# Nineteen rounds of five weight lanes, and nine token tiles that stay in SBUF

**Trace summary.** The page is one execution under the profiler, slowest core; times in us unless marked ns, Lnnn a source line. Parts: engine busy times, 40 slices in busy tenths (PEclk is TensorE's granted clock), DMA queues, the critical chain, the costliest instruction groups (busy, mean ns, idle before and its releaser), DMA issues.

```text
span 2511.5 us, 30297 instructions; the slowest of 8 cores (2460.5 to 2511.5 us)
## 1 busy us (share of the span) xinstructions
PE 1730.5 (69%) x9563; PEld 843.0 (34%) x9739; DVE 893.5 (36%) x1599; ACT 518.6 (21%) x846; POOL 801.6 (32%) x836
## 2 busy tenths in 40 slices
PE   2979758587887858822474879869597788789200
PEld 1434324243443324411222434334243344344100
DVE  4564212121222212248657665212122222222355
ACT  5101112121222212212335201112122222222000
POOL 0001325354554534410000101336264465465000
PEclk9989979788999979965685899989798899899655
DMA  8976989999999998069794999999999899981598
GB/s 231 142 132 113 193 187 190 191 202 198 194 189 215 206 182 199 27 211 307 220 153 82 161 124 159 220 214 211 220 221 218 221 200 188 228 214 31 197 316 298
DMA packets 139754, 477.29 MB, mean 190 GB/s; under 512 B 63557, under 2 KB 63685, under 8 KB 121170
## 3 DMA queue, kind: packets, MB, share of 16 engines
q0 software_dynamic: 104400, 349.49, 71.9%
q1 hardware_dynamic: 33026, 117.45, 13.7%
q10 hardware_dynamic: 2176, 8.39, 1.1%
HBM read 1344.41 MB, written 167.77 MB: 602 GB/s over the span
## 4 chain that ended last, share of the span: by engine, by line
PE 36%; DMA 29%; DVE 12%; another core or an unknown queue 11%; issue 7%; ACT 2%; POOL 1%; DVEq 0%; ACTq 0%; SPq 0%; POOLq 0%
DMA x_sb<-wch,idxwi 13%; PE pa L364 8%; DMA x_sb<-xs_d 8%; PE pa L375 7%; PE pb L348 6%; DMA wT<-wch,idxwi 5%; PE pb L300 4%; DVE x_sb L884 4%; PE pa L282 2%; PE pa L270 2%; DMA xfm<-wch,idxwi 2%; PE pb L325 2%; DMA xln_d<-xln 1%; PE pb L334 1%
## 5 line engine op out<-in xcount | busy, mean ns | idle before, releaser
L857 DVE COPY hfm<-pb 128x512 bf16<-128x512 bf16 x192 | 81.6, 425 | 827.9 <-PE pb L334 579.8
L364 PE MATMUL pa<-wT,xgT 128*128 128x512 bf16 x766 | 208.2, 420 | 130.9 <-DMA wT<-wch,idxwi 119.6
L993 ACT COPY x_sb<-pb 128x512 f32<-128x512 f32 x256 | 146.5, 587 | 485.7 <-PE pb L348 369.4
L1003 ACT ACTIVATE sG<-pa 128x512 bf16<-128x512 f32 x192 | 115.1, 600 | 511.2 <-PE pa L364 420.9
L348 PE MATMUL pb<-wT,hfm 128*128 128x512 bf16 x768 | 188.3, 389 | 33.8 <-DVE hfm L857 23.6
L884 DVE SCALAR_TENSOR_TENSOR x_sb<-wT,w4a,x_sb 128x1024 f32<-128x1024 f32 x128 | 164.4, 1284 | 124.2 <-DMA x_sb<-xs_d 113.4
L1086 POOL DMA_INDIRECT xln<-xln_d,rowi x64 | 66.0, 1031 | 444.6 <-issue 154.4
L872 DVE TENSOR_TENSOR sG<-pa,sG 128x512 bf16<-128x512 f32 x192 | 132.2, 689 | 211.8 <-remote 102.5
L849 DVE COPY xgT<-pb 128x1024 bf16<-128x1024 bf16 x192 | 132.6, 690 | 166.5 <-remote 72.9
L375 PE MATMUL pa<-wT,xgT 128*128 128x512 bf16 x768 | 185.2, 385 | 0.0
L364 PE MATMUL pa<-x_sb,xgT 128*128 128x512 bf16 x512 | 134.4, 410 | 63.3 <-DMA x_sb<-wch,idxwi 50.3
(11 more groups left out here) (207 smaller groups left out, 2367.9 us busy)
## 6 DMA issues: line engine op xcount, KB each, us to landing
wT<-pout_d SPq DMA_DIRECT2D x32, 2048.0 KB, 10.4
wcache<-wch POOLq DMA_DIRECT2D x32, 1024.0 KB, 64.7
xs_d<-x_sb SPq DMA_DIRECT2D x32, 512.0 KB, 30.5
x_sb<-xs_d SPq DMA_DIRECT2D x32, 512.0 KB, 12.0
x_sb<-x ACTq DMA_DIRECT2D x8, 1024.0 KB, 17.2
wT<-wsh POOLq DMA_DIRECT2D x4, 2048.0 KB, 16.7
y<-x_sb SPq DMA_DIRECT2D x16, 512.0 KB, 14.0
xln_d<-xln SPq DMA_DIRECT2D x22, 256.0 KB, 3.0
```

The lines of the kernel that those rows point to most:

```text
L364: i_ = te.matmul(pGU[k % 2][:, 0:512], xT[:, 128 * kk:128 * (kk + 1)], wL[b][:, 512 * kk:512 * (kk + 1)], start=(kk == 0), stop=(kk == KC ...
L993: s.copy(out=mixsc[q][:, 512 * h2:512 * (h2 + 1)], in_=pD[h2][:, 0:512]).then_inc(S["sp_ev"], 1)
```

**Starting point.**

| what | us |
|---|---|
| median of three runs | 2514.45 (2495.37 to 2528.22) |
| the profiled execution, its own time | 2513.07 |
| its span, slowest core (6) | 2511.5 |
| span of the other cores | 2460.5 to 2505.0 |
| busy PE, DVE, POOL, ACT | 1730.5, 893.5, 801.6, 518.6 |

**Reference program.**

```python
x = x + 0.5 * ffn(layernorm(x))
x = x + attention(layernorm(x))       # causal, one head of 128
x = x + 0.5 * ffn(layernorm(x))       # same weights again

def ffn(h):                           # h: 2048 x 1024
    # router: 32 experts in 4 groups, the best 4 experts of the best 2 groups,
    # weights w from sigmoid scores, normalised and scaled by 2.5
    mixed = sum over the 4 chosen experts e of
            w[e] * (silu(h @ gate[e].T) * (h @ up[e].T)) @ down[e].T   # inner width 512
    shared = (silu(h @ sg.T) * (h @ su.T)) @ sd.T                      # inner width 1024
    return mixed + shared
```

**Change tried.** There are 95 slots in five lanes of 19, not 96 in six of 16. The lanes lie over wT1, wT0, x tiles 0 to 5, wT2 and the transposed tokens. Only token tiles 0 to 6 are stored and read back; tiles 7 to 15 stay in x_sb. The result buffers of the sparse stage are five, three of them in other places. The shared expert is computed in two halves of its inner width: the first half for all tokens, then the second, each half with its own down product, so that x is added to twice; the store of x runs beside the second half. Eight of the copies to wcache are issued at slots 80 to 94 of the first sparse stage and no longer after the merge.

```diff
@@ -26,11 +26,12 @@
 KC = H // 128
 IC = I // 128
 NSUB = NTW // 128
-NSCHED = (4 * T) // 128 + 32
-NL = 6
+NSCHED = (4 * T + 32 * 127) // 128
+NL = 5
 PL = NSCHED // NL
-XB = 6
-MX = 6
+XB = 5
+MX = 5
+NX = 7
 WCOL = ((0, 8192), (8192, 12288))
 
 SEM_NAMES = (
@@ -39,7 +40,7 @@
     "rt_mm", "rt_sg", "rt_sel", "rt_rk", "rt_ab", "rt_r", "rt_row",
     "w_gu0", "w_gu1", "w_dn0", "w_dn1", "w_cv",
     "sh_g", "sh_u", "sh_act", "sh_mul", "sh_d", "sh_acc",
-    "xs_a", "xs_b", "xs_c",
+    "xs_a", "xs_b",
     "sp_x0", "sp_x1", "sp_x2", "sp_x3", "sp_x4", "sp_x5", "sp_tr", "sp_xt",
     "sp_wg0", "sp_wg1", "sp_wg2", "sp_wg3", "sp_wg4", "sp_wg5",
     "sp_wd0", "sp_wd1", "sp_wd2", "sp_wd3", "sp_wd4", "sp_wd5",
@@ -97,15 +98,15 @@
     xln = sb("xln", [128, 2 * 1024], BF16)
     wT_sb = [sb(f"wT{b}", [128, 12288], BF16) for b in range(3)]
     x_b = x_sb[:, :].bitcast(BF16)
-    wL = [x_b[:, 0:12288], wT_sb[1][:, 0:12288], x_b[:, 12288:24576],
-          wT_sb[0][:, 0:12288], wT_sb[2][:, 0:12288], xfm[:, 0:12288]]
+    wL = [wT_sb[1][:, 0:12288], wT_sb[0][:, 0:12288], x_b[:, 0:12288],
+          wT_sb[2][:, 0:12288], xfm[:, 0:12288]]
     mgb = [wT_sb[b][:, 0:8192].bitcast(F32) for b in (0, 2)]
     xg2 = sb("xg2", [128, 1024], BF16)
     xgT = sb("xgT", [128, 2 * 1024], BF16)
     sG = sb("sG", [128, IC * NTW], BF16)
-    hfm = sb("hfm", [128, 2 * IC * NTW], BF16)
-    xg = [xln[:, 0:1024], xln[:, 1024:2048], xg2[:, :]] + [
-        hfm[:, 1024 * i:1024 * (i + 1)] for i in (1, 2, 3)]
+    hfm = sb("hfm", [128, IC * NTW], BF16)
+    xg3 = sb("xg3", [128, 1024], BF16)
+    xg = [xln[:, 0:1024], xln[:, 1024:2048], xg2[:, :], xg3[:, :], hfm[:, 1024:2048]]
     hb = [sG[:, 1024:1536], sG[:, 1536:2048]]
     hT = [hfm[:, 0:512], hfm[:, 512:1024]]
     qfm = wT_sb[1][:, 0 * T:1 * T]
@@ -152,8 +153,9 @@
     mxn = sb("mxn", [128, TT], F32)
     mlo = sb("mlo", [128, TT], F32)
     rsc = xgT[:, 0:1024].bitcast(F32)
-    mixsc = [spool[:, 0:1024], spool[:, 1024:2048]] + [
-        x_sb[:, 1024 * t:1024 * (t + 1)] for t in (12, 13, 14, 15)]
+    xtail = xfm[:, 12288:16384].bitcast(F32)
+    mixsc = [spool[:, 0:1024], spool[:, 1024:2048], xtail[:, 0:1024],
+             xtail[:, 1024:2048], x_sb[:, 6144:7168]]
     triu128 = sb("triu128", [128, 128], BF16)
     selbf = spool_b[:, 1024:1536]
     jcol = sb("jcol", [128, 1], F32)
@@ -196,7 +198,7 @@
     schedf = wr[:, 3584:3584 + NSCHED]
     schede = wr[:, 3712:3712 + NSCHED]
     oha = [wT_sb[1][:, 8192 + 512 * i:8192 + 512 * (i + 1)] for i in range(2)]
-    ohb = [wT_sb[1][:, 9216 + 768 * i:9216 + 768 * (i + 1)] for i in range(2)]
+    ohb = [wT_sb[1][:, 9216 + 768 * i:9216 + 768 * i + 8 * NSCHED] for i in range(2)]
     pTf = pB[:, 1024:1536]
     pCtx = (pD0, pD1)
     pSum = (pTf, pX)
@@ -253,16 +255,16 @@
         te.wait_ge(S["rt_ab"], TT * inv + t + 1)
         for k in range(4):
             i_ = te.matmul(pR, oha[t % 2][:, 128 * k:128 * (k + 1)],
-                           ohb[t % 2][:, 192 * k:192 * (k + 1)],
+                           ohb[t % 2][:, 2 * NSCHED * k:2 * NSCHED * (k + 1)],
                            start=(t == 0 and k == 0), stop=(t == TT - 1 and k == 3))
         i_.then_inc(S["rt_r"], 1)
 
     def pe_shared_gu(te, inv, q):
-        nt, a, c = q // 8, q // 4 % 2, q % 4
+        a, nt, c = q // 16, q // 4 % 4, q % 4
         i = 32 * inv + q
         wT = wT_sb[2 * a]
         gps, ups = pGU[2 * (q % 2)], pGU[2 * (q % 2) + 1]
-        if q in (0, 4):
+        if q in (0, 16):
             te.wait_ge(S[f"w_gu{a}"], 16 * (inv + 1))
         if i >= 2:
             te.wait_ge(S["sh_act"], i - 1)
@@ -285,36 +287,36 @@
                 start=(kk == 0), stop=(kk == KC - 1))
         i_.then_inc(S["sh_u"], 1)
 
-    def pe_shared_down(te, inv, nt):
-        te.wait_ge(S["sh_mul"], 32 * inv + 8 * (nt + 1))
-        if nt == 0:
-            te.wait_ge(S["w_dn0"], 16 * (inv + 1))
-            te.wait_ge(S["w_dn1"], 16 * (inv + 1))
+    def pe_shared_down(te, inv, blk_):
+        a = blk_ // 4
+        te.wait_ge(S["sh_mul"], 32 * inv + 4 * (blk_ + 1))
+        if blk_ % 4 == 0:
+            te.wait_ge(S[f"w_dn{a}"], 16 * (inv + 1))
         for gi in range(2 * NSUB):
             s_, h2 = gi // 2, gi % 2
-            D = 32 * inv + 8 * nt + gi
+            D = 64 * inv + 8 * blk_ + gi
             if D >= 2:
                 te.wait_ge(S["sh_acc"], D - 1)
-            for ac in range(2 * IC):
-                o = 8192 + 1024 * (ac % 4) + 512 * h2
+            for c in range(IC):
+                o = 8192 + 1024 * c + 512 * h2
                 i_ = te.matmul(
                     pD[gi % 2][:, 0:512],
-                    hfm[:, NTW * ac + 128 * s_:NTW * ac + 128 * (s_ + 1)],
-                    wT_sb[2 * (ac // 4)][:, o:o + 512], start=(ac == 0), stop=(ac == 7))
+                    hfm[:, NTW * c + 128 * s_:NTW * c + 128 * (s_ + 1)],
+                    wT_sb[2 * a][:, o:o + 512], start=(c == 0), stop=(c == IC - 1))
             i_.then_inc(S["sh_d"], 1)
 
     def pe_shared(te, inv):
         for q in range(32):
             pe_shared_gu(te, inv, q)
-            if q in (8, 16, 24):
-                pe_shared_down(te, inv, q // 8 - 1)
+            if q >= 4 and q % 4 == 0:
+                pe_shared_down(te, inv, q // 4 - 1)
             if 12 <= q < 20:
                 for t in range(2 * q - 24, 2 * q - 22):
                     pe_rows(te, inv, t)
             if q == 8:
                 pe_rank(te, inv)
-        pe_shared_down(te, inv, 3)
-        te.wait_ge(S["sh_acc"], 32 * (inv + 1))
+        pe_shared_down(te, inv, 7)
+        te.wait_ge(S["sh_acc"], 64 * (inv + 1))
         te.wait_ge(S["rt_row"], inv + 1)
 
     def pe_sp_xtr(te, inv, k):
@@ -817,11 +819,14 @@
         elif q == 20:
             dve_slots(v, dv, inv)
 
-    def dve_shared_acc(v, inv, nt):
+    def dve_shared_acc(v, inv, blk_):
         for gi in range(2 * NSUB):
-            t, h2 = NSUB * nt + gi // 2, gi % 2
+            D = 64 * inv + 8 * blk_ + gi
+            t, h2 = NSUB * (blk_ % 4) + gi // 2, gi % 2
             xsub = x_sb[:, 1024 * t + 512 * h2:1024 * t + 512 * (h2 + 1)]
-            v.wait_ge(S["sh_d"], 32 * inv + 8 * nt + gi + 1)
+            v.wait_ge(S["sh_d"], D + 1)
+            if blk_ >= 4:
+                v.wait_ge(S["sh_acc"], D - 31)
             v.scalar_tensor_tensor(out=xsub, in0=pD[gi % 2][:, 0:512], scalar=0.5,
                                    in1=xsub, op0=ALU.mult,
                                    op1=ALU.add).then_inc(S["sh_acc"], 1)
@@ -831,15 +836,15 @@
             dve_bias(v)
         for q in range(32):
             i = 32 * inv + q
-            if q in (8, 16, 24):
-                dve_shared_acc(v, inv, q // 8 - 1)
+            if q >= 4 and q % 4 == 0:
+                dve_shared_acc(v, inv, q // 4 - 1)
             dve_route_step(v, dv, inv, q)
             v.wait_ge(S["sh_u"], i + 1)
             v.wait_ge(S["sh_act"], i + 1)
-            v.tensor_mul(out=hfm[:, NTW * (q % 8):NTW * (q % 8 + 1)],
+            v.tensor_mul(out=hfm[:, NTW * (q % 4):NTW * (q % 4 + 1)],
                          in0=pGU[2 * (q % 2) + 1][:, 0:NTW],
                          in1=sG[:, NTW * (q % 4):NTW * (q % 4 + 1)]).then_inc(S["sh_mul"], 1)
-        dve_shared_acc(v, inv, 3)
+        dve_shared_acc(v, inv, 7)
 
     def dve_sp_xt(v, inv, k):
         J = NSCHED * inv + k
@@ -876,7 +881,7 @@
     def dve_merge(v, inv, t):
         xt = x_sb[:, 1024 * t:1024 * (t + 1)]
         b = t % 2
-        v.wait_ge(S[f"mg_ld{b}"], 32 * ((TT // 2) * inv + t // 2 + 1))
+        v.wait_ge(S[f"mg_ld{b}"], 16 * (MGL[b][TT // 2 - 1] * inv + MGL[b][t // 2]))
         for k in range(4):
             M = 4 * t + k
             if 4 * TT * inv + M >= 1:
@@ -986,8 +991,8 @@
         q = k % MX
         for h2 in range(2):
             s.wait_ge(S["sp_d"], 2 * J + h2 + 1)
-            if k == 2:
-                s.wait_ge(S["xs_c"], 64 * (inv + 1))
+            if k == 4:
+                s.wait_ge(S["xs_b"], 16 * (inv + 1))
             if k >= MX:
                 s.wait_ge(S[f"sp_st{q}"], 16 * ((NSCHED // MX) * inv + k // MX))
             s.copy(out=mixsc[q][:, 512 * h2:512 * (h2 + 1)],
@@ -1045,6 +1050,7 @@
         n(g.affine_select(out=ident[:, :], in_=ident[:, :], compare_op=ALU.not_equal,
                           fill=1.0, base=0, pattern=[[-1, 128]], channel_multiplier=1))
         n(g.memset(xg2[:, :], 0.0))
+        g.memset(xg3[:, :], 0.0)
         n(g.memset(maskq[:, :], 0.0))
         n(g.memset(maskk[:, :], 0.0))
         n(g.memset(triu128[:, :], 0.0))
@@ -1115,17 +1121,16 @@
         g.wait_ge(S["rt_row"], inv + 1)
         for p in range(3):
             g.wait_ge(S[f"ln_st{p}"], 16 * LNS[p] * (inv + 1))
-        for k in range(3):
+        for k in range(4):
             pool_sp_x(g, inv, k, bound)
         for k in range(NL):
-            if k == 0:
+            if k == 1:
+                g.wait_ge(S["sh_d"], 64 * inv + 32)
+            elif k == 2:
```

(34 more changed lines are left out.)

**Outcome.** The kernel now needs 1.4% more time.

| kernel | us, median | ratio to the kernel before, 95% interval |
|---|---|---|
| before | 2513.98 (2495.37 to 2528.22, five runs) | |
| changed | 2547.35 (2538.95 to 2562.2, five runs) | 1.0142 [1.0092, 1.0193] |

The change made the kernel slower, by 1.4%, about 36 us: clear of noise, though within the 2% that the chances speak of. The forecast was 2460 us. In some executions, whatever the kernel, the cores of one die show a lower granted clock and take longer, so kernels are compared here by the others, and "core medians" are the medians of each core's span over the executions in which its own die is free of it.

A forecast was written before the change was run, and what follows sets the result against it. The prediction took transfers to set the pace in both sparse stages, with PE waiting mostly for expert weights. Its terms, -32, -20, -14, -20, +25 and +7 us, were summed to -54 us, or 2460 us, range 2408 to 2522.

The forecast's parts named there:

- the chances: For the whole kernel's time: 0.53 faster by over 2%, 0.40 within 2%, 0.07 slower.
- The copies: Eight copies leave 1390 to 1605 us, DMA share 0.96, for the first sparse stage's idle tail: -20 us.
- The accumulations: Shared expert, both stages: 64 more accumulations, each about 0.7 us on DVE, partly hidden: +7 us.
- The merges: First and last merge, both bound by transfers: 4.5 MB less is worth 16 us in each, -32 us.
- The stores left out: End of each shared stage: nine stores fewer, 20 us of transfer where Pool's fetches waited; half counted, -20 us.
- The lanes: Sparse stages: weights asked for five slots ahead, not six, some 42 us instead of 50: +25 us over both.
- one slot fewer in each layer: PE-bound tail of the sparse stages: one slot less, about 7 us each, -14 us for two.
- The rival named in the prediction: Fewer lanes leave the queue empty between reloads; PE's weight waits grow 100 us, time 2525 us, not faster; no separate chance.

**Why the prediction was wrong.**

The forecast was a gain of 54 us, and measured was a loss of about 36. Two terms make up most of the 90 us between them: eight copies of weights moved into the tail of the first sparse stage, forecast as 20 us won and measured as 27 lost, and the doubled accumulations of the shared expert, forecast as 7 us and measured as 36.

**The copies: the sign was wrong, and they are what turns the change into a loss.** The prediction moved them from a stretch called bound by transfers into a tail called idle. With only these eight copies put back behind the merge, the changed kernel takes 2514.6 us, ratio 1.0036 [0.9998, 1.0074] to the kernel before; with them in the tail it is 1.0142 [1.0092, 1.0193]. They cost some 27 us: 17 in the first sparse stage, 14 in the first merge, by the means of the eight cores. Two readings failed together.

First, the stretch that they left was called bound by transfers because its DMA share was 0.96. A full queue is a price only if something waits for it. The weights of the second layer's sparse stage can't be asked for before the routing's last result. In the changed kernel with the copies put back, the queues fall to a share of 0.27 for a stretch of 45 us before that; with the copies gone to the tail they are at 0.04 for 95 us, and the second sparse stage takes 698 us either way. In the kernel before, something did wait: its 16 stores of x go through the same stretch, and the third lane's fetch waits for them. With only the copies moved there, that wait fell from 42.0 to 33.5 us in the mean of the cores and the second sparse stage from 707 to 698 us. So the gain that the prediction named, 20 us, was some 8 in the old layout and nothing in the new one, where seven stores come later and the wait is 26 to 27 us with or without the copies. The Trainium skill says in "Perfetto Trace Analysis", section "Identifying the Most-Contended Engine", that with 16 DMA engines their occupancy is misleading, and goes by HBM utilization in its place. The windows of core 6 with the copies put back agree: their stretch has a share of 0.99 at 145 GB/s, and the first merge 0.81 at 261 GB/s.

Second, the tail that they went to was called idle from the rows of one core, the slowest one. Here are the last 100 us of the first sparse stage in the kernel before, on core 6 and on core 2.

```profile
984.00:1084.00 100.00, 90.69 (x528) 45.64 (x535) 26.38 (x45) 26.25 (x46) 42.23 (x42) 0.97 0.19 58
```

```profile
996.00:1096.00 100.00, 88.57 (x522) 44.14 (x520) 26.14 (x44) 26.62 (x46) 42.37 (x43) 0.97 0.60 152
```

The DMA share is 0.19 on core 6, the lowest of the eight, 0.60 on core 2 and 0.43 in the mean. Eight copies fill it to 1.00 in either kernel. PE's busy share of these 100 us then falls from 90% to 85% in the old layout and from 89% to 80% in the changed one, where it is 0.52 full without the copies. The last stores of results stand behind the copies in GpSimd's queue, so the first read of the merge is issued 9.0 to 18.3 us after the stage's last matmul instead of 3.6.

With only the copies moved in the six-lane kernel, the ratio to it was 1.0024 [0.9984, 1.0063], no loss clear of noise in the time. The medians of the cores' spans rose all the same, by 16 us in the mean and by 39 on core 2, while core 6, the slowest before, rose by 2. In the changed kernel the same copies cost 32 us in the mean and 27 in the time. So they cost something in both layouts, and in the mean twice as much together with the rest of the change, which the prediction never priced together. What doubles the cost is shown only in part: the 8 us of the second layer are no longer there to be won. The rest is open.

**The merges: right for the last, wrong for the first.** 16 us less were forecast in each, both being called bound by transfers. The last merge fell by 21 us (168 to 147). The first rose by 9, and without the copies it is 147 us, only some 5 less than before. It is not bound as the last one is: DVE also does the next layernorm there and is busy 111 of 152 us. Its waits for the reads, in us, times and the longest, are these on core 6 before, in the first merge and then in the last.

```profile
DVE x_sb L884 <- DMA x_sb<-xs_d: 30.8, 13, 19.1
```

```profile
DVE x_sb L884 <- DMA x_sb<-xs_d: 82.6, 16, 19.4
```

Past the wait for the first tile the first merge had 12 us to give, the last one 63. The Trainium skill says in "DMA: Bandwidth & Descriptors", section "Issuing engines are not separate DMA queues", that transfers issued by different engines run on the same 16 DMA engines and interleave. The traces agree: the stores of x, issued by SyncE, landed in 34.0 us (median, core 6) beside the copies that GpSimd had issued, and in 18.3 with eight of these moved away, and the first four reads of the first merge took 26.5 us behind the copies and 22.5 without them, in the mean of the cores.

**The accumulations: mis-sized, 7 us forecast and 36 measured.** They were called partly hidden. Both shared stages grew by 17 to 19 us in every kernel that has the halves, and the halves put alone into the kernel before made it slower, 1.0163 [1.0032, 1.0295]. A group of four matmuls (0.87 us) is shorter than DVE's turn with two PSUM buffers (0.98 us), which gives 8 us a stage; the rest is in waits for DVE, which has the routing beside it, and was not separated further. It is not the part to take out alone, though: with the shared expert whole again the changed kernel took 2549.5 to 2561.4 us, and its sparse stages, on the cores that can be compared, took 16 us more each, with a lane less filled ahead.

**The stores left out.** Nine of sixteen were to save 20 us at the end of the shared stages. GpSimd's two waits for them did fall, from 86.4 to 60.0 us on core 6, but the stages grew, and no run separates this term.

**The lanes: wrong in sign in the mean, and the mean isn't the metric.** Forecast were 25 us lost by five lanes and 14 won by one slot fewer in each layer, 11 lost together. With five lanes put alone into the kernel before, the first sparse stage was 13 us shorter in the mean and the second as it was, and the medians of the cores' spans fell by 20 us in the mean, by some 50 on cores 0, 3 and 4. But the time is that of the slowest core: core 5 took 14 us more, core 6 the same, and no gain in the time can be told. Core 6 was the only one whose rows were read; after the change core 5 stands beside it. Without the copies the changed kernel's cores are 15 us faster in the mean than before, and the slowest is level. Why core 5 loses where core 3 gains is open.

**The rival named in the prediction**, 100 us more of weight waits and 2525 us, came true in part as a mechanism and not as a price. PE's waits for weights rose on core 6 from 209 to 275 us and on core 5 from 245 to 300, fell on cores 0 and 3, and went from 254 to 270 in the mean; core 6's two sparse stages together took only 3 us more. (By the prediction's own terms, 100 us in place of the 25 makes 2535 us, not 2525.)

**What to carry to other kernels.**

Before work is moved into an idle stretch, ask whether it is idle on every core and still idle once the other parts of the same change are in, and before it is moved out of a full one, ask what waits for that queue: a share of 0.96 was worth 8 us in one layout and nothing in the other. A stage is bound by transfers only as far as an engine waits for them: look at the waits past the first one. Splitting an accumulation doubles the evictions; compare the length of one matmul group with the turn of the engine that empties it. A program that is timed by its slowest core needs the sum on several cores, and over several executions, because a change can move the mean and leave the slowest core alone.

**What the runs showed of the hardware.**

An accumulation of 128x512 from PSUM took 0.69 us on DVE, and with two buffers and a hand-over of 0.17 and 0.41 us it repeated every 0.98 us, slower than four matmuls at full clock (0.87 us). After PE had been idle for 5.6, 6.6 and 9.4 us before a weight arrived, eight matmuls took 3.57 us instead of 1.73, so such a wait cost at least 1.8 us more than its length; after 0.46 us of idleness they did not. Transfers lengthened those behind them in the same engine's queue (a last store of results landed in 7.50 and 15.55 us instead of 2.07) and those that another engine issued (stores of x in 34.0 us instead of 18.3, medians of core 6).
